# Pair 0's first layer in plain fp32, an earlier self weight, and new instruction sequences, in a four-layer graph network on 8 cores

## The chip, the cores and the metric

The kernel runs on the 8 cores of one Trainium2 chip. Each core takes 16 of the 128 graphs, as 8 pairs, and no data goes between cores. The metric is the device time of the slowest core, in microseconds.

## What is computed

For each graph (128 nodes, 256 features, an own 128x128 adjacency matrix with few entries) four layers follow one another, each with a residual around it:

```
h = max(layernorm(x), 0)
x = x + L0(h)   # relu(h @ Wself + (adj @ h / max(deg, 1e-6)) @ Wagg), deg = row sums of adj
h = max(layernorm(x), 0)
x = x + L1(h)   # softmax over nodes of sum(scores(q, k) * adj), times v
h = max(layernorm(x), 0)
x = x + L2(h)   # three graph convolutions with biases, relu after the first two
h = max(layernorm(x), 0)
x = x + L3(h)   # relu of 3 hops of attention diffusion, each with its weight
```

## The kernel before

Two graphs make a pair, and a step works on a pair `j` (0 to 7), or on one graph `g` (0 or 1) of it. Every engine runs a list of steps that is written out as a table: `TENSOR`, `SCALAR`, `VECTOR` and `GPSIMD`. An entry such as `sage_y/3.4` is step `sage_y` of pair 3 in PSUM bank 4. Each engine works its table strictly in order and waits on semaphores, so the place of an entry decides what is queued behind a wait. The tables interleave the pairs: while one pair is in layer 3, others are in layer 0 or 1.

Products with weights need fp32 precision. They are made from operands that are split into a high and a low half in fp32r: ScalarE copies the high half, VectorE subtracts it for the low one, and `product` issues three fp32r matmuls (lines 965, 966, 967), low weight half, low activation half, and both high halves. Transposes (`turn...`, `trans`, lines 983, 1001, 1185), adjacency products with raw data (`near1`, `near2`, `adj_k`, lines 1129 and 1141) and small ones are plain fp32.

The first layer of pair `j` goes so. `stats`, `moments` and `rstd` give mean and inverse deviation of each node. `z` is x minus the mean, times the inverse deviation, times the degree (the degree is taken out again later, since relu commutes with a positive factor). `turn0` transposes z on TensorE, ScalarE takes relu of it as high half, VectorE the low half. `sage_y` is that times `w_agg`; ScalarE and VectorE copy it out in two halves, times 1/degree. `self0` and `self1` are that times `w_self` for graph 0 and 1, and stay open in their banks; `sage0` and `sage1` add the product of the transposed adjacency and `sage_y` there. ScalarE takes relu times 1/degree into `sage_relu`, and GpSimd adds it to x (`x1`).

Pair 0 has steps of its own (`turn_first`, `first_stats` and so on, and `split_first` for the two halves of `w_agg`), one graph at a time, because everything else waits for it. The PE runs `WARM_UP` = 20 transposes of the identity matrix first, and `FILL` gives further ones ahead of some steps (line 945).

Loads: SyncE issues x of pair 0 (two halves), adjT of pair 0, x of pair 1, adjT of pair 1, `w1` (the self weight), x and adj of pair 2, and so on. ScalarE issues adj of pair 0 and `w0` (the aggregate weight). The row sums that give the degree are taken on VectorE (`degree`), for the pairs in `DEGREE_BY_TENSOR` by TensorE from adjT (`node_deg`, line 992).

Of the kernel before, what the change touches and what calls it, by code (L numbers as in the profile page):

```python
# [5 lines left out]
F32 = mybir.dt.float32  # L6
# [9 lines left out]
WARM_UP = 20  # L16
FILL = {("turn_first", 1): 9, ("node_deg", 1): 2, ("sage_y", 0): 2, ("sage0", 0): 0}
# [6 lines left out]
DEGREE_BY_TENSOR = (1,)  # L24
# [40 lines left out]
    turn0/6 turn1/3 split_att/0 sage0/5 scale0/7 qkv0/2 qkv1/2 sage_y/6 adj_hi/7 split/5 scale2/0 turn0/7 qkv1/3
    near1/0 qkv0/3 turn1/4 sage0/6 softmax/2 sage1/6 split/6 hid1/0 sage_y/7 scale2/1 qkv0/4 qkv1/4 softmax/3 near2/0
    turn1/5 near1/1 hid2/0 sage1/7 hid2_hi/0 qkv0/5 sage0/7 scale2/2 split/7 qkv1/5 softmax/4 turn1/6 near1/2 hid1/1
    supp3/0 near2/1 scale2/3 qkv1/6 hid2/1 hid2_hi/1 qkv0/6 near1/3 hid1/2 softmax/5 split/8 supp3/1 near2/2 scale3/0
    turn1/7 turn3/0 scale2/4 softmax/6 hid2/2 hid1/3 hid2_hi/2 near1/4 near2/3 qkv0/7 scale3/1 qkv1/7 diff_y1/0
    supp3/2 scale2/5 hid2/3 hid2_hi/3 hid1/4 near1/5 turn3/1 diff_y0/0 scale2/6 near2/4 hid1/5 supp3/3 att_rows/0  # L70
    exponent/0 near1/6 softmax/7 transition/0 trans/0 near2/5 hid2/4 hid2_hi/4 diff_y0/1 diff_y1/1 scale3/2 supp3/4
# [1230 lines left out]
```

## Time and profile before

| | us |
|---|---|
| median of 3 runs | 183.56 |
| the runs | 182.41, 183.56, 183.85 |
| the profiled execution | 183.48 |
| its span on the slowest core (core 1) | 181.5 |
| its other cores | 180.1 to 180.8 |
| PE busy on core 1 | 174.6 |

The time of an execution is about 2.0 us longer than the span from the first to the last instruction on the slowest core. PE is TensorE's matmuls, PEld its weight loads, DVE is VectorE, ACT ScalarE, POOL GpSimd and SP SyncE. A core whose PE is always busy ends sooner only if work is taken from PE, if PE starts real work sooner, or if its clock is higher.

### The profile page before, as it was taken

How to read it: one execution, taken by the hardware profiler on the slowest of the kernel's cores; microseconds unless marked ns; L12 is line 12 of the kernel's file. 1: busy time of each engine (PE TensorE's matmuls, PEld its weight loads, DVE VectorE, ACT ScalarE, POOL GpSimd, SP SyncE). 2: the span in 40 equal slices, each digit the busy share in tenths (PEclk: the TensorE clock that was granted, in tenths of full speed). 3: DMA queues.
4: the chain of work that ended last, by engine and by line, in shares of the span. 5: the costliest groups of instructions: out<-in, count | busy, mean ns of one | idle time of the engine just before them, and what ended most of it. 6: DMA issues, size and time to landing. Idle time of an engine off the chain costs nothing.

```text
span 181.5 us, 4277 instructions; the slowest of 8 cores (180.1 to 181.5 us)
## 1 busy us (share of the span) xinstructions
PE 174.6 (96%) x1407; PEld 173.1 (95%) x1407; DVE 141.3 (78%) x479; ACT 118.9 (65%) x282; POOL 89.5 (49%) x162
## 2 busy tenths in 40 slices
PE   6699999999999999999999999999999999999993
PEld 6599998999999999999999999999999999999992
DVE  2597998998989797999995977885656964875563
ACT  3238788668776749578859577696865476478610
POOL 2255878837647448616353207281073208963052
PEclk9969999999999999999999999999999999999999
DMA  6899991000000000000000000000001101003013
GB/s 156 243 290 327 359 240 69 2 4 0 4 2 0 0 4 0 2 4 0 0 2 4 0 4 0 0 4 0 2 4 59 58 4 60 0 4 116 0 58 116
DMA packets 5636, 9.96 MB, mean 55 GB/s; under 512 B 752, under 2 KB 2416, under 8 KB 5616
## 3 DMA queue, kind: packets, MB, share of 16 engines
q1 hardware_dynamic: 5328, 9.31, 16.3%
q10 hardware_dynamic: 288, 0.39, 0.7%
q8 instruction: 11, 0.18, 0.4%
q14 instruction: 9, 0.07, 0.1%
HBM read 7.61 MB, written 2.10 MB: 53 GB/s over the span
## 4 chain that ended last, share of the span: by engine, by line
PE 85%; POOL 4%; DMA 3%; DVE 3%; ACT 1%; issue 1%; ACTq 0%; POOLq 0%; DVEq 0%
PE bank L965 22%; PE bank L966 22%; PE bank L967 22%; PE bank L1129 8%; PE bank L983 5%; DMA qkv_s<-in_packed_dram 3%; PE bank L1141 2%; POOL given L432 1%; POOL rstd L397 1%; PE bank L1185 1%; PE bank L1163 1%; ACT z_s L533 1%; PE bank L945 1%; PE bank L1148 0%; PE bank L1154 0%
## 5 line engine op out<-in xcount | busy, mean ns | idle before, releaser
L391 POOL TENSOR_SCALAR var_eps<-mean_var 128x2 f32<-128x2 f32 x30 | 7.0, 234 | 52.5 <-DVE mean_var L697 51.8
L965 PE MATMUL bank<-w_hop_lo,hT_hi_s 128*128 128x256 f32 (+1 forms) x96 | 27.8, 290 | 0.0
L966 PE MATMUL bank<-w_hop_hi,hT_lo_s 128*128 128x256 f32 (+1 forms) x96 | 27.0, 281 | 0.0
L967 PE MATMUL bank<-w_hop_hi,hT_hi_s 128*128 128x256 f32 (+1 forms) x96 | 27.0, 281 | 0.0
L397 POOL TENSOR_TENSOR rstd<-var_eps,minus_half 128x2 f32<-128x2 f32 x30 | 22.9, 764 | 0.7
L689 DVE BATCH_NORM_STATS2 stats<-given 128x6 f32<-128x256 f32 x60 | 22.1, 410 | 0.5 <-POOL given L432 0.3
L533 ACT ACTIVATE z_s<-given,shift,rstd 128x256 f32<-128x256 f32 x32 | 17.5, 601 | 3.1 <-POOL shift L411 3.1
L965 PEld LDWEIGHTS bank<-w_hop_lo,hT_hi_s 128*128 128x128 f32 x96 | 18.1, 189 | 0.1
L966 PEld LDWEIGHTS bank<-w_hop_hi,hT_lo_s 128*128 128x128 f32 x96 | 18.2, 190 | 0.0
L967 PEld LDWEIGHTS bank<-w_hop_hi,hT_hi_s 128*128 128x128 f32 x96 | 18.1, 188 | 0.0
L454 POOL TENSOR_TENSOR given<-floored_s,given 128x512 f32<-128x512 f32 x7 | 9.0, 1289 | 17.9 <-DVE floored_s L902 17.9
L773 DVE TENSOR_TENSOR near_lo_s<-bank,near_hi_s 128x512 fp32r<-128x512 f32 x16 | 10.8, 683 | 4.6 <-ACT near_hi_s L505 4.6
L983 PE MATMUL bank<-ident,z_s 128*128 128x128 f32 x92 | 13.7, 273 | 0.1
L505 ACT ACTIVATE near_hi_s<-bank 128x512 fp32r<-128x512 f32 x16 | 9.4, 593 | 6.5 <-PE bank L1129 6.5
L432 POOL TENSOR_TENSOR given<-sage_relu_s,given 128x512 f32<-128x512 f32 x8 | 10.3, 1292 | 4.5 <-ACT sage_relu_s L559 4.5
L781 DVE SCALAR_TENSOR_TENSOR hT_lo_s<-bank,hT_hi_s 128x512 fp32r<-128x512 f32 x16 | 10.8, 677 | 2.0 <-ACT hT_hi_s L505 2.0
L505 ACT ACTIVATE hT_hi_s<-bank 128x512 fp32r<-128x512 f32 x16 | 9.6, 597 | 3.1 <-PE bank L983 2.5
L965 PE MATMUL bank<-w_qkv_lo,hT_hi_s 128*128 128x384 f32 x32 | 11.3, 353 | 0.0
L983 PEld LDWEIGHTS bank<-ident,z_s 128*128 128x128 f32 x92 | 10.6, 141 | 0.5 <-issue 0.3
L902 DVE TENSOR_TENSOR floored_s<-bank,minus_bias_diff 128x256 f32<-128x256 f32 x16 | 6.7, 422 | 5.4 <-PE bank L967 5.3
L966 PE MATMUL bank<-w_qkv_hi,hT_lo_s 128*128 128x384 f32 x32 | 10.8, 337 | 0.0
L967 PE MATMUL bank<-w_qkv_hi,hT_hi_s 128*128 128x384 f32 x32 | 10.8, 337 | 0.0
(169 smaller groups left out, 667.1 us busy)
## 6 DMA issues: line engine op xcount, KB each, us to landing
given<-in_packed_dram SPq DMA_DIRECT2D x4, 512.0 KB, 10.2
out_dram<-given SPq DMA_DIRECT2D x7, 256.0 KB, 2.0
z_s<-in_packed_dram SPq DMA_DIRECT2D x4, 256.0 KB, 10.9
given<-in_packed_dram SPq DMA_DIRECT2D x7, 128.0 KB, 6.3
given<-in_packed_dram SPq DMA_DIRECT2D x2, 384.0 KB, 7.8
hid_s<-in_packed_dram SPq DMA_DIRECT2D x2, 256.0 KB, 12.0
floored_s<-in_packed_dram SPq DMA_DIRECT2D x2, 256.0 KB, 10.7
qkv_s<-in_packed_dram SPq DMA_DIRECT2D x1, 384.0 KB, 8.5
```

Source lines behind the costliest of these rows:

```text
L397: nc.gpsimd.tensor_tensor(rstd[l][j][:], var_eps[l][j][:], minus_half[:], ALU.pow).then_inc(got[f"rstd{l}"], 1)
L432: nc.gpsimd.tensor_tensor(xs[j], sage_relu[j][:], xs[j], ALU.add).then_inc(got["x1"], 1)
L505: nc.scalar.activation(halves[j][0][:], view(held or step, j, *dims), func).then_inc(hi[step], 1)
L533: last = nc.scalar.activation(z[l][j][:, g, :], xs[j][:, g, :], func, bias=shift[l][j][:, g:g + 1], scale=factor[:, g:g + 1])
L689: last = nc.vector.bn_stats(stats[l][j][:, g, :], xs[j][:, g, :])
L773: nc.vector.tensor_tensor(l[:], view(held or step, j, *dims), h[:].bitcast(F32), ALU.subtract).then_inc(read[step], 1)
L781: nc.vector.scalar_tensor_tensor(l[:].rearrange("p a b c -> p (a b c)"), view(step, j, 2 * fc * P), 0.0, h[:].bitcast(F32).rearrange("p a ...
L965: nc.tensor.matmul(out_ap, lh, rl, start=start, stop=False, skip_group_check=True)
L966: nc.tensor.matmul(out_ap, ll, rh, start=False, stop=False, skip_group_check=True)
L967: return nc.tensor.matmul(out_ap, lh, rh, start=False, stop=stop, skip_group_check=True)
L983: last = nc.tensor.transpose(v[:, g, c, :], z[l][j][:, g, c * P:(c + 1) * P], ident[:])
L1129: last = nc.tensor.matmul(v[:, c, g, :], h[j][:, g, c * P:(c + 1) * P], adj_t_sb[j][:, g, :], start=True, stop=True)
```

## The change

Four things change.

- **Pair 0's first layer in plain fp32.** Its z is only x minus the mean. `turn_first` is copied out once (relu, fp32) and is multiplied by the raw `w0` and `w1` in single fp32 matmuls (`aggregate_first`, `self_first`), as soon as these have landed, and by raw adjT (`spread_first`). The inverse deviation comes in when ScalarE copies `sage_y` and the self products out, the degree when VectorE combines both (`combine`); ScalarE takes the relu after that in SBUF. The splits of `w_agg` and `w_self` stay, for pairs 1 to 7, and `split_first` goes.
- **Loads.** `w0` is the second load of SyncE and `w1` the fourth, ahead of x of pair 1; the second half of x of pair 0 is issued by ScalarE; adj of pair 0 is loaded among the last, and its degree is made by TensorE (`node_deg/0`).
- **Warm-up.** 8 plain matmuls of zeros take the place of 20 transposes, and start one memset earlier; the fills are 4 ahead of `sage_y/0` and 3 ahead of `turn0/1`.
- **Sequences.** All four tables are written anew.

```diff
-WARM_UP = 20
-FILL = {("turn_first", 1): 9, ("node_deg", 1): 2, ("sage_y", 0): 2, ("sage0", 0): 0}
+WARM_UP = 8
+FILL = {("sage_y", 0): 4, ("turn0", 1): 3, ("sage0", 0): 0}
-DEGREE_BY_TENSOR = (1,)
+DEGREE_BY_TENSOR = (0, 1)
 TENSOR = """
-    turn_first/0.4 turn_first/1.5 node_deg/1.0 sage_y/0.5 self1/0.3 turn0/1.6 self0/0.7 sage0/0 sage1/0 self0/1.5
-    turn0/2.1 sage_y/1.6 self1/1.7 sage_y/2.0 sage1/1 sage0/1 turn0/3.2 self0/2.1 self1/2.6 turn1/0.3 sage_y/3.4
+    turn_first/0.1 turn_first/1.3 node_deg/0.2 sage_y/0.7 node_deg/1.5 self0/0.3 self1/0.2 sage0/0.4 sage1/0.6
+    turn0/1.7 self1/1.0 turn0/2.2 sage_y/1.4 self0/1.5 self1/2.3 sage_y/2.1 turn0/3.7 self0/2.2 sage0/1 turn1/0.6
...
 SCALAR = """
-    split_first/0 turn_first/0 split_first/1 turn_first/1 split/1 adj_hi/0 adj_hi/1 sage_y/0 turn0/1 adj_hi/2 scale0/2
+    turn_first/0 split/0 adj_hi/0 turn_first/1 split/1 sage_y/0 self0/0 self1/0 sage0/0 turn0/1 sage1/0 scale0/2
...
-            for g in range(2):
-                sp.dma_start(xs[0][:, g, :], rows_of(f"x0{g}")).then_inc(x_first_landed[g], DMA_INC)
+            sp.dma_start(xs[0][:, 0, :], rows_of("x00")).then_inc(x_first_landed[0], DMA_INC)
+            load_weight(0)
             sp.dma_start(adj_t_sb[0].rearrange("p g m -> p (g m)"), rows_of("adjT0")
                          ).then_inc(adj_t_first_landed, DMA_INC)
+            load_weight(1)
             load_x(1)
             load_adj_t(1)
-            load_weight(1)
...
-            act.dma_start(adj_sb[0].rearrange("p g m -> p (g m)"), rows_of("adj0")
-                          ).then_inc(adj_first_landed, DMA_INC)
-            act.dma_start(stage[0], rows_of("w0")).then_inc(w_landed[0], DMA_INC)
+            act.dma_start(xs[0][:, 1, :], rows_of("x01")).then_inc(x_first_landed[1], DMA_INC)
...
+            def combine(g):
+                dve.wait_ge(mm[f"sage{g}"], 1)
+                dve.wait_ge(self_read[g], 1)
+                dve.wait_ge(got["deg_inv"], 1)
+                nc.vector.scalar_tensor_tensor(sage_relu[0][:, g, :], view(f"sage{g}", 0, feat), deg_inv[0][:, g:g + 1],
+                                               sage_relu[0][:, g, :], ALU.mult, ALU.add).then_inc(got["combined"], 1)
...
             def aggregate_first():
                 free_bank("sage_y", 0)
+                pe.wait_ge(w_landed[0], DMA_INC)
                 v = view("sage_y", 0, 2, feat)
                 for g in range(2):
                     pe.wait_ge(read["turn_first"], g + 1)
                     for c in range(fc):
-                        pe.wait_ge(w_first_lo, c + 1)
-                        last = product(v[:, g, :], pick(hT[0][0], g, c), pick(w_agg, c), start=c == 0, stop=c == fc - 1)
+                        last = nc.tensor.matmul(v[:, g, :], first_hT[:, g, c, :], w_stage[0][:, c, :],
+                                                start=c == 0, stop=c == fc - 1)
                 last.then_inc(mm["sage_y"], 1)
...
-            pe.wait_ge(const_made, 3)
-
-
+            pe.wait_ge(const_made, 1)
             for _ in range(WARM_UP):
-                nc.tensor.transpose(bank_of(*tensor_order[0])[:, 0:P], ident[:], ident[:])
+                nc.tensor.matmul(bank_of(*tensor_order[0])[:, 0:P], prob[0][:], prob[0][:], start=True, stop=True)
+            pe.wait_ge(const_made, 4)
```

**TensorE, from its first instruction on.** z0_s0 is z of pair 0, z0_s1 that of pair 1; qkv_s1 and z2_s1 are the buffers in which w0 and w1 land. Before:

```order
L1192 MATMUL bank4<-ident 128x128 x20
L1001 MATMUL bank4<-ident,z0_s0 128x128 x2
L945 MATMUL bank5<-ident 128x128 x9
L1001 MATMUL bank5<-ident,z0_s0 128x128 x2
L945 MATMUL bank0<-ident 128x128 x2
L992 MATMUL bank0<-minus_half,given_1 128x1 x2
L945 MATMUL bank5<-ident 128x128 x2
L965 MATMUL bank5<-w_agg_lo,hT0_hi_s0 128x256
L966 MATMUL bank5<-w_agg_hi,hT0_lo_s0 128x256
L967 MATMUL bank5<-w_agg_hi,hT0_hi_s0 128x256
```

The same place now, up to the first product of pair 1:

```order
L1232 MATMUL bank1<-prob_s0 128x128 x8
L1024 MATMUL bank1<-ident,z0_s0 128x128 x2
L1024 MATMUL bank3<-ident,z0_s0 128x128 x2
L1015 MATMUL bank2<-minus_half,given_0 128x1 x2
L966 MATMUL bank7<-ident 128x128 x4
L1034 MATMUL bank7<-qkv_s1,sage_relu_s1 128x256 x4
L1015 MATMUL bank5<-minus_half,given_1 128x1 x2
L1044 MATMUL bank3<-z2_s1,sage_relu_s1 128x256 x2
L1044 MATMUL bank2<-z2_s1,sage_relu_s1 128x256 x2
L1051 MATMUL bank4<-z1_s1,given_0 128x256
L1051 MATMUL bank6<-z1_s1,given_0 128x256
L966 MATMUL bank7<-ident 128x128 x3
```

The 30 fp32r products of pair 0's first layer, which stood in a row with `turn0/1` among them, are 10 plain matmuls, all ahead of `turn0/1`, and the wait for adjT of pair 1 (`given_1` in line 1015) stands between `sage_y/0` and the self products.

**VectorE around z of pair 1 (z0_s1), before,** with the semaphores waited for:

```order
L766 RECIPROCAL deg_inv<-deg_floor 128x2 [waits deg_floor]
L721 TENSOR_TENSOR rstd_deg<-rstd0,deg_floor 128x1 [waits deg_floor,first_rstd]
L714 TENSOR_SCALAR var_eps0<-mean_var0 128x1 [waits first_moments]
L727 TENSOR_SCALAR z0_s1<-given_1,mean_var0,rstd_deg 128x256 [waits first_rstd_deg]
L653 TENSOR_TENSOR w_self_lo<-z2_s1,w_self_hi 128x512 [waits w_hi]
L689 BN_STATS stats0<-given_2 128x6 [waits given_landed2]
```

The same place now, to the low half of pair 1's transposes (hT0_lo_s1):

```order
L706 BN_STATS stats0<-given_2 128x6 [waits given_landed2]
L706 BN_STATS stats0<-given_2 128x6
L738 TENSOR_TENSOR rstd_deg<-rstd0,deg_floor 128x1 [waits deg_floor,first_rstd]
L714 BN_AGGR mean_var0<-stats0 128x2 [waits stats0]
L714 BN_AGGR mean_var0<-stats0 128x2
L738 TENSOR_TENSOR rstd_deg<-rstd0,deg_floor 128x1 [waits deg_floor,first_rstd]
L756 TENSOR_SCALAR z0_s1<-given_1,mean_var0,rstd_deg 128x256 [waits first_rstd_deg] x2
L745 SCALAR_TENSOR_TENSOR sage_relu_s0<-bank4,deg_inv,sage_relu_s0 128x256 [waits deg_inv,self_read0,sage0_mm]
L776 TENSOR_REDUCE deg<-given_2 128x2 [waits given_landed2]
L745 SCALAR_TENSOR_TENSOR sage_relu_s0<-bank6,deg_inv,sage_relu_s0 128x256 [waits deg_inv,self_read1,sage1_mm]
L785 TENSOR_SCALAR deg_floor<-deg 128x2 [waits deg]
L788 RECIPROCAL deg_inv<-deg_floor 128x2 [waits deg_floor]
```

z of pair 1 now stands behind the statistics of pair 2, and behind it, ahead of pair 1's low half, stand the two combines of pair 0.

**VectorE at its end** (floored_s1 and given_7 are pair 7's). Before:

```order
L902 TENSOR_TENSOR floored_s1<-bank2,minus_bias_diff 128x256
L911 TENSOR_TENSOR given_7<-floored_s1,given_7 128x256
L902 TENSOR_TENSOR floored_s1<-bank3,minus_bias_diff 128x256
L911 TENSOR_TENSOR given_7<-floored_s1,given_7 128x256
L140 UNCONDITIONAL_BRANCH
```

Now:

```order
L795 TENSOR_TENSOR diff_lo_s1<-bank4,diff_hi_s1 128x512
L924 TENSOR_TENSOR floored_s1<-bank6,minus_bias_diff 128x256
L924 TENSOR_TENSOR floored_s1<-bank7,minus_bias_diff 128x256
L933 TENSOR_TENSOR given_7<-floored_s1,given_7 128x256 x2
L139 UNCONDITIONAL_BRANCH
```

The last two output additions have moved behind both floorings.

## Rows read from the trace of the kernel before

**Rows 1.** Stages of core 1: length, busy time (instructions) of each engine, PEclk, DMA share, GB/s.

```profile
9.00:18.00 9.00, 8.64 (x59) 8.47 (x60) 7.87 (x32) 5.35 (x13) 4.83 (x10) 0.81 0.95 307
27.00:160.00 133.00, 132.77 (x1090) 132.01 (x1089) 109.15 (x364) 93.94 (x222) 68.27 (x123) 1.00 0.03 10
160.00:178.40 18.40, 18.40 (x156) 18.19 (x155) 11.14 (x41) 10.00 (x29) 6.98 (x6) 1.00 0.12 44
```

**Rows 2.** Cores of the profiled execution.

```profile
core 1: 181.5 us, clock 0.991
...
core 5: 180.8 us, clock 1.000
core 6: 180.2 us, clock 0.999
```

**Rows 3.** PE of core 1: start, length, line, count, idle time before.

```profile
9.27 0.45 PE L1001 MATMUL bank<-ident,z_s 128*128 128x128 f32 x2 [1.89 <-DVE z_s L727]
10.99 0.56 PE L965 MATMUL bank<-w_agg_lo,hT_hi_s 128*128 128x256 f32 x1
...
16.98 0.60 PE L983 MATMUL bank<-ident,z_s 128*128 128x128 f32 x4
```

**Rows 4.** PE of core 6, the same columns.

```profile
1.55 4.40 PE L1192 MATMUL bank<-ident 128*128 128x128 f32 x20 [1.55 <-POOL ident L380]
...
6.22 1.15 PE L945 MATMUL bank<-ident 128*128 128x128 f32 x9
8.24 0.44 PE L1001 MATMUL bank<-ident,z_s 128*128 128x128 f32 x2 [0.88 <-DVE z_s L727]
...
9.80 0.36 PE L965 MATMUL bank<-w_agg_lo,hT_hi_s 128*128 128x256 f32 x1
...
15.39 0.60 PE L983 MATMUL bank<-ident,z_s 128*128 128x128 f32 x4
```

**Rows 5.** DVE of core 6 in its first microseconds.

```profile
3.50 0.43 DVE L704 BATCH_NORM_STATS2 stats<-given 128x6 f32<-128x256 f32 x1 [3.50 <-DMA given<-in_packed_dram]
...
4.16 0.17 DVE L709 BATCH_NORM_AGGREGATE mean_var<-stats 128x2 f32<-128x6 f32 x1
...
7.77 0.41 DVE L727 TENSOR_SCALAR z_s<-given,mean_var,rstd_deg 128x256 f32<-128x256 f32 x1
...
12.90 0.86 DVE L791 SCALAR_TENSOR_TENSOR sage_y_lo_s<-bank,deg_inv,sage_y_hi_s 128x256 fp32r<-128x256 f32 x2
13.67 0.68 DVE L740 SCALAR_TENSOR_TENSOR hT_lo_s<-bank,hT_hi_s 128x512 fp32r<-128x512 f32 x1
```

**Rows 6.** DMA issues of core 6 (issued at 1.16, 2.1, 2.6, 3.5): KB, us to landing.

```profile
qkv_s<-in_packed_dram ACTq DMA_DIRECT2D x1, 256.0 KB, 4.9
...
given<-in_packed_dram SPq DMA_DIRECT2D x1, 256.0 KB, 5.8
...
given<-in_packed_dram SPq DMA_DIRECT2D x1, 128.0 KB, 6.1
...
given<-in_packed_dram SPq DMA_DIRECT2D x1, 384.0 KB, 6.8
```

**Rows 7.** PE of core 6: plain fp32 of 128 columns, then fp32r of 256.

```profile
73.10 1.06 PE L1129 MATMUL bank<-given,hid_s 128*128 128x128 f32 x8
73.92 0.36 PE L965 MATMUL bank<-w_gcn_lo,near_hi_s 128*128 128x256 f32 x1
74.12 0.28 PE L966 MATMUL bank<-w_gcn_hi,near_lo_s 128*128 128x256 f32 x1
74.24 0.29 PE L967 MATMUL bank<-w_gcn_hi,near_hi_s 128*128 128x256 f32 x1
```

**Rows 8.** DVE of core 1 at its end.

```profile
178.44 0.42 DVE L902 TENSOR_TENSOR floored_s<-bank,minus_bias_diff 128x256 f32<-128x256 f32 x1
178.96 0.43 DVE L911 TENSOR_TENSOR given<-floored_s,given 128x256 f32<-128x256 f32 x1
```

**Rows 9.** ACT of core 6: the high half of a weight.

```profile
9.56 0.63 ACT L490 ACTIVATE w_self_hi<-z_s 128x512 fp32r<-128x512 f32 x1 [0.47 <-DMA z_s<-in_packed_dram]
```

More of the change, by code:

```diff
@@ L65 @@
[L65 to L69, printed above, removed]
@@ L109 @@
-    y0/7 diffuse1/7 y1/7
+    first_stats/0 first_moments/0 first_stats/1 first_moments/1 first_var/0 first_scale/0 first_scale/1 degree_inv/0
+    first_var/1 split/0 split/1 first_stats/2 first_stats/3 first_moments/2 first_moments/3 first_var/2 degree_inv/1
+    first_var/3 stats0/2 first_factor/2 moments0/2 first_factor/3 first_scale/2 first_scale/3 combine/0 degree/2
+    combine/1 degree_inv/2 turn0/1 stats0/3 degree/3 moments0/3 degree_inv/3 stats1/0 turn0/2 moments1/0 degree/4
+    stats0/4 stats0/5 sage_y/1 scale1/0 moments0/4 degree/5 turn0/3 split/2 moments0/5 degree_inv/4 degree_inv/5
@@ L543, in adj_hi, with sage_y_first, self_first, do @@
                 return do
+            def sage_y_first():
+                act.wait_ge(mm["sage_y"], 1)
+                act.wait_ge(got["first_rstd"], 2)
+                v = view("sage_y", 0, 2, feat)
+                for g in range(2):
+                    last = nc.scalar.activation(first_y[:, g, :], v[:, g, :], ACT.Copy, scale=rstd[0][0][:, g:g + 1])
+                last.then_inc(read["sage_y"], 1)
+            def self_first(step, g):
+                def do(_):
+                    act.wait_ge(self_mm[g], 1)
+                    act.wait_ge(got["first_rstd"], 2)
+                    nc.scalar.activation(sage_relu[0][:, g, :], view(step, 0, feat), ACT.Copy,
+                                         scale=rstd[0][0][:, g:g + 1]).then_inc(self_read[g], 1)
+                return do
             def sage_y_hi(j):
+                if j == 0:
+                    return sage_y_first()
                 act.wait_ge(mm["sage_y"], j + 1)
@@ L1009, in aggregate_first, with self_first, spread_first @@
                     for c in range(fc):
-                        pe.wait_ge(w_first_lo, c + 1)
-                        last = product(v[:, g, :], pick(hT[0][0], g, c), pick(w_agg, c), start=c == 0, stop=c == fc - 1)
+                        last = nc.tensor.matmul(v[:, g, :], first_hT[:, g, c, :], w_stage[0][:, c, :],
+                                                start=c == 0, stop=c == fc - 1)
                 last.then_inc(mm["sage_y"], 1)
+            def self_first(step, g):
+                free_bank(step, 0)
+                pe.wait_ge(w_landed[1], DMA_INC)
+                pe.wait_ge(read["turn_first"], g + 1)
+                v = view(step, 0, feat)
+                for c in range(fc):
+                    last = nc.tensor.matmul(v, first_hT[:, g, c, :], w_stage[1][:, c, :], start=c == 0, stop=c == fc - 1)
+                last.then_inc(self_mm[g], 1)
+            def spread_first(step, g):
+                free_bank(step, 0)
+                pe.wait_ge(adj_t_first_landed, DMA_INC)
+                pe.wait_ge(read["sage_y"], 1)
+                nc.tensor.matmul(view(step, 0, feat), adj_t_sb[0][:, g, :], first_y[:, g, :],
+                                 start=True, stop=True).then_inc(mm[step], 1)
             def aggregate(j):
@@ L1099, in do @@
                 def do(j):
+                    if j == 0:
+                        return self_first(step, g)
                     free_bank(step, j)
                     weight_split(step, j)
[L1102 to L1105 removed]
+                    pe.wait_ge(read["turn0"], j)
                     v = view(step, j, feat)
```

231 lines of the change are left out of this document (116 added, 115 removed).

## The prediction

> **What bounds the kernel now.** I read the stages first, then the cores, then the starts of two cores. From 27 us on PE is busy 132.77 of 133 us, and without a break from 160 us to its end at 178.4 [rows 1]. No wait is left in the body that an order could remove, so the time is the moment at which PE comes into unbroken work, plus the work. The end is the same sum for all cores, so the start decides: core 6 issues its first product at 9.80 and ends at 180.2; core 1 issues it at 10.99, at half clock, and ends at 181.5 [rows 2 to 4]. Core 1's PE stood idle 1.89 us ahead of 9.27, and its granted clock is 0.81 over 9 to 18 us, against 1.00 on core 6 [rows 1, 3]: it went to 1.2 GHz for part of that stage. At the transposes of pair 2 core 1 stands at 16.98, core 6 at 15.39 [rows 3, 4]: 1.6 us, most of which is the difference of 1.3 us at the end. I use these transposes (`turn0/2`) as the waypoint: up to there both orders have done the same on PE, all of pair 0's first layer, `turn0/1` and one self product of pair 1.
>
> **The PE work that changes.** 30 fp32r matmuls of 256 columns at a pace of 0.12 us [rows 7] are 3.6 us. Their 10 plain fp32 ones aren't in the trace with 256 columns. The nearest row has 128 columns, in two records each: 8 records from 73.10 to 73.92 [rows 7], so 0.205 us for one matmul. With twice the columns one costs between 0.24 us (each of its two passes paced like an fp32r one) and 0.41 us (double). I take 0.41, since a transpose too takes as long as its columns say; 10 are 4.1 us, +0.5 us, and -1.2 us at the other end. This stands inside the start, where it is not added to the end but to the path below. One thing in the body changes for certain: after a plain fp32 group the first fp32r matmul takes 0.20 us to the next, not 0.12 [rows 7]. The table before has 56 such passages, the new one 52: 4 x 0.08 = -0.3 us. Counting is by the two tables.
>
> **The new start, worked on core 6.** The first half of x lands at 3.45, so VectorE goes 3.50, statistics 0.43, moments 0.17, the same for the second half, then the variance and two scalings of 0.41, which start 0.33 apart [rows 5]. The factor is gone, and with it the wait for GpSimd's power. z of graph 0 is there at about 5.3, z of graph 1 at about 5.65 (before: 5.88 and 8.2). Of the loads: counted on both queues, x of pair 1 was complete at 1,024 KB and landed at 2.1 + 5.8 = 7.9; now it is complete at 1,152 KB. adjT of pair 1 landed at 8.7 with 1,152 KB and now has 1,280; x and adj of pair 2 landed at 10.3 with 1,792 KB and now has 1,664 [rows 6]. At the 307 GB/s of rows 1, 128 KB are 0.4 us: x of pair 1 lands at 8.3, adjT of pair 1 at 9.1, pair 2 at 9.9. w0 landed at 6.1 with its queue in competition; now it lands at 5.3 (512 KB in all), adjT of pair 0 near 6.1, w1 near 7.2. ScalarE: `turn_first/0` 5.8 to 6.2, the split of w0 0.63, adjT some 0.4, `turn_first/1` to 7.4 [rows 9]. PE: transposes to 6.1, `node_deg/0` to 6.7, fills to 7.1, `sage_y/0` 7.1 to 8.9, then it waits for adjT of pair 1; `node_deg/1` to 9.5, four self matmuls to 11.2, two sage matmuls to 12.0. VectorE meanwhile: splits to 8.8, statistics of pair 1 to 9.9, those of pair 2, z of pair 1 done at 12.65. `turn0/1` runs to 13.1. Now comes **the new wait**: PE's next step, `self1/1`, needs the low half of pair 1, and ahead of it on VectorE stand combine 0, degree of pair 2, combine 1 and its floor and inverse (12.65 + 0.4 + 0.35 + 0.4 + 0.35 = 14.15), then 0.68 for the low half [rows 5]: 14.8. PE stands 1.7 us. After `self1/1` the waypoint comes at 15.5 (scale0/2 on ScalarE is due at the same time), against 15.39. The earlier start of 2.7 us is paid back: PE gets to the end of pair 0 sooner and finds pair 1, which is bound by its load and by VectorE, where it was. **On a core at full clock: +0.1 us.**
>
> **The clock.** Core 6's 20 warm-up transposes take 0.22 us each from 1.55 on, its 9 fills from 6.22 on 0.13 [rows 4]: it is at 1.2 GHz for most of the warm-up, and at 2.4 GHz by the fills. In the new order 8 matmuls of zeros at twice 0.205 = 0.41 us run from 1.0 to 4.3, and PE is idle from 4.3 to 5.3, which the longer warm-up covered. I expect some cores to reach 2.4 GHz only after `sage_y/0` has begun. If a core comes up at 10.4, `sage_y/0` ends near 10.8 instead of 8.9, the sage matmuls at 13.9, and combine, low half and `self1/1` hang on them; the waypoint is then at 17.0. That is core 1's 16.98. The metric is the slowest of 8, so I take such a core: **+0.1 us against the profiled execution**, in place of the 1.89 us stall that cost core 1 its clock. The Trainium skill, in TensorE: Matmul & The Clock Gate, Part 4, says that transposes don't count as busy for the clock as matmuls do. By that rule real matmuls would bring the clock up where transposes don't; the trace differs from it, since the pace on core 6 doubles with transposes alone.
>
> **The end.** The last flooring now goes ahead of both additions. Before, the last addition ended 0.43 us after 178.96, PE at 178.40 [rows 1, 8]. Now the addition of graph 0 starts about 0.35 us after the last flooring begins and that of graph 1 another 0.35 later, at PE's end + 0.75 instead of + 0.56: +0.2 us. The output transfers follow at the same distance.
>
> **Sum,** against the execution's own 183.48 us: start +0.1, passages -0.3, end +0.2, the rest of the body 0: **183.5 us**. The profiled execution lies 0.1 us under the median of the three runs, so I compare with 183.56 directly: no change. 1% (1.8 us) is about what a measurement can tell from no change.
>
> **Rivals.**
>
> *A, every core is at full clock from pair 0 on.* The matmuls of the warm-up are long and a gap of 1.0 us may not matter: core 6 had a gap of 0.88 us ahead of its second transposes and stayed up [rows 2, 4]. Then the slowest core is like the slowest undisturbed one before, core 5 with 180.8 [rows 2]: 180.8 + 0.1 - 0.3 + 0.2 + 2.0 = 182.8; with core 6 as the measure 182.2. If the plain matmuls cost 0.24 us and VectorE, which loses 1 us or more of work up to the waypoint (the low half of `sage_y`, 0.86, that of `turn_first`, about as much, and a degree sum, less two combines) [rows 5], comes to the low half 1 us sooner, 181.3. The Trainium skill's rule above would point here too. 0.33, of which 0.18 under 181.7.
>
> *B, the slow side: the new wait of 1.7 us at 13.1 to 14.8 costs the clock.* Core 1 lost it after 1.89 us idle [rows 3], and this one comes on every core, whatever the load does. Core 1 stood 1.6 us behind core 6 after it [rows 3, 4]. It adds to a start as late as forecast, for the cores that come up late: 183.5 + 1.6 = 185.1. It decides when the wait grows over about 1.9 us, for example by a late x of pair 2, which VectorE waits for ahead of z of pair 1. 0.14.
>
> *C, the new tables leave waits in the body.* The old ones leave 0.23 us in 133 [rows 1], so there is nothing to gain and only something to lose. VectorE has 24 us of slack there, but a low half late by 0.3 us at each of 8 pairs is 2.4 us: 185.9. 0.08.
>
> *D, the fp32 path doesn't start sooner,* because w0 lands late: as the second load of one queue it could take as long as x of pair 1 did, landing at 7.9. Then `sage_y/0` is at 9.7, as in the clock case, and the time 183.5 again; this costs nothing beyond the forecast, and is held in it.
>
> **Chances and range.** Forecast (with D) 0.45, A 0.33, B 0.14, C 0.08. The forecast's own range is 182.7 to 184.4. The range for 8 in 10 takes in most of A and the near part of B: 181.3 to 185.3. Faster by over 1% (under 181.7): 0.18 from A, 0.02 from the forecast, 0.20. Slower by over 1% (over 185.4): 0.07 of C, 0.05 of B and 0.01 of the forecast, 0.13. Within: 0.67.
>
> **What the changed profile would show.** z of pair 0 at 5.3 and 5.65, first fp32 matmul of `sage_y/0` between 6.5 and 7.5, at 0.41 us each at full clock. x of pair 1 used no earlier than 8.2. An idle time of PE of 1.2 to 1.9 us ahead of the first `w_self_lo` product of pair 1, released by VectorE. The transposes of pair 2 at 15.3 to 17.2, spread by when each core's clock comes up. Over 27 to 160 us PE busy over 132.5. I would be wrong if that wait isn't there, if all cores pass the waypoint before 15, or if the body shows idle time over 1 us.

## The result: 0.7% slower, with a late core in most executions

The changed kernel takes 184.83 us, the kernel before 182.72 (medians of 20 runs each). The ratio is 1.0067, with an interval of 1.0045 to 1.0088. The medians lie further apart (1.2%) than the ratio says: 12 of the 20 runs of the kernel before are at 182.2 to 182.8 us and 7 at 183.5 to 184.0, and its median falls among the first. Three executions in a slower state (204.72 us before; 186.02 and 186.70 us of the changed kernel) are in the medians and in the counts of cores below, but in none of the ratios, and the table of the experiments leaves such executions out of its columns on cores. The forecast was 183.5 against 183.56, no change. The profiled execution of the changed kernel took 183.41 us, 2.0 us of it outside the span of its slowest core.

The cores of that execution, which answer to [rows 2]:

```profile
core 0: 181.2 us, clock 0.999
core 1: 181.4 us, clock 0.991
core 2: 181.0 us, clock 1.000
core 3: 179.7 us, clock 0.996
...
core 6: 179.4 us, clock 0.996
```

Five cores end at 179.2 to 179.7, which is 0.5 to 1.0 us ahead of core 6 before (180.2); three end at 181.0 to 181.4. Over the 20 runs the median core is at 180.35 us, but the slowest of eight has a median of 182.9. One core in seven is over 182 (22 of 160), and 16 of the 20 executions have at least one such core. Most cores gained a little, and the metric takes the one that didn't.

TensorE's (PE's) timeline of core 6 (start, length, line, count, idle time before), as [rows 4]:

```profile
0.98 3.47 PE L1232 MATMUL bank<-prob_s 128*128 128x128 f32 x16 [0.98 <-POOL prob_s L381]
5.27 0.63 PE L1024 MATMUL bank<-ident,z_s 128*128 128x128 f32 x4 [0.82 <-DVE z_s L752]
...
6.95 1.89 PE L1034 MATMUL bank<-qkv_s,sage_relu_s 128*128 128x256 f32 x8
...
9.15 1.97 PE L1044 MATMUL bank<-z_s,sage_relu_s 128*128 128x256 f32 x8
10.96 1.03 PE L1051 MATMUL bank<-z_s,given 128*128 128x256 f32 x4
...
12.15 0.60 PE L1006 MATMUL bank<-ident,z_s 128*128 128x128 f32 x4
14.31 0.35 PE L988 MATMUL bank<-w_self_lo,hT_hi_s 128*128 128x256 f32 x1 [1.56 <-DVE hT_lo_s L762]
...
15.18 0.63 PE L1006 MATMUL bank<-ident,z_s 128*128 128x128 f32 x4
```

L1034 is `sage_y/0` in plain fp32, L1044 the self products and L1051 the two aggregations; each matmul has two records. The next to last row shows the new wait ahead of `self1/1`; the last is the waypoint `turn0/2`. Now core 0, which ended 1.8 us later:

```profile
5.43 1.08 PE L1024 MATMUL bank<-ident,z_s 128*128 128x128 f32 x4 [0.67 <-DVE z_s L752]
7.91 3.03 PE L1034 MATMUL bank<-qkv_s,sage_relu_s 128*128 128x256 f32 x8
11.14 1.97 PE L1044 MATMUL bank<-z_s,sage_relu_s 128*128 128x256 f32 x8
14.14 0.60 PE L1006 MATMUL bank<-ident,z_s 128*128 128x128 f32 x4
16.24 0.35 PE L988 MATMUL bank<-w_self_lo,hT_hi_s 128*128 128x256 f32 x1 [1.50 <-DVE hT_lo_s L762]
17.03 0.60 PE L1006 MATMUL bank<-ident,z_s 128*128 128x128 f32 x4
```

The same four transposes take 1.08 us in place of 0.63, and the same `sage_y/0` takes 3.03 in place of 1.89: this core is still at 1.2 GHz, and comes up within `sage_y/0`. All that follows hangs on it, and the waypoint is 1.85 us later. The granted clock doesn't tell this: core 0's mean is 0.999, and it reads 1.00 in every microsecond up to 19 us, though the transposes take nearly twice their time. The length of a known group does tell it.

Core 2 is like core 0. Core 1, the slowest, is late in another way:

```profile
4.96 0.63 PE L1024 MATMUL bank<-ident,z_s 128*128 128x128 f32 x4 [0.29 <-DVE z_s L752]
6.71 0.61 PE L1015 MATMUL bank<-minus_half,given 128*128 128x1 f32 x4 [1.13 <-DMA given<-in_packed_dram]
...
7.65 3.42 PE L1034 MATMUL bank<-qkv_s,sage_relu_s 128*128 128x256 f32 x8
```

Its transposes took 0.63 us, so it was at full clock at 4.96. Then PE waited 1.13 us for adjT of pair 0, and the clock was lost again: the granted clock is 0.50 from 8 to 11 us, and nearly all of `sage_y/0` is at half clock. Its waypoint is at 17.32. So there are two kinds of late core in the same execution: one that comes up late, and one that comes up and falls again. A wait of this length doesn't always do it: core 2 of after_again (below) waited 1.17 us at the same place and stayed up.

Core 1 by stages, as [rows 1], and VectorE's end on core 4, as [rows 8]:

```profile
9.00:18.00 9.00, 7.50 (x40) 6.48 (x40) 7.69 (x31) 4.74 (x12) 4.86 (x11) 0.87 0.99 277
27.00:160.00 133.00, 133.00 (x1096) 132.59 (x1095) 108.39 (x368) 95.21 (x227) 62.92 (x119) 1.00 0.04 12
```

```profile
175.43 0.78 DVE L924 TENSOR_TENSOR floored_s<-bank,minus_bias_diff 128x256 f32<-128x256 f32 x2 [0.74 <-PE bank L990]
...
176.12 0.75 DVE L933 TENSOR_TENSOR given<-floored_s,given 128x256 f32<-128x256 f32 x2
```

PE is busy 133.00 of 133 us. From the waypoint to the start of the last product (L990) the changed kernel takes 160.3 to 160.4 us on every core (core 6: 15.18 to 175.61; core 0: 17.03 to 177.32), the kernel before 161.0 to 161.4: 0.8 us less. From that start to the end of the span it takes 3.7 to 3.9 us, against 3.4 to 3.7 before: 0.3 us more. w0, which [rows 6] had with 4.9 us from issue to landing, now takes 3.8 (core 0):

```profile
qkv_s<-in_packed_dram SPq DMA_DIRECT2D x1, 256.0 KB, 3.8
```

### The profile page after: what moved, and what is told of

It reads as the page before. It is cut to its first block, busy times and chain, and to the rows that moved or that the text cites. A ratio compares the mean times of both kernels' runs of the same rounds, so it can differ in the third digit from the quotient of the medians.

```text
span 181.4 us, 4244 instructions; the slowest of 8 cores (179.2 to 181.4 us)
## 1 busy us (share of the span) xinstructions
PE 174.0 (96%) x1391; PEld 171.7 (95%) x1391; DVE 138.4 (76%) x473; ACT 120.1 (66%) x283; POOL 88.1 (49%) x162
## 4 chain that ended last, share of the span: by engine, by line
PE 94%; DMA 3%; DVE 1%; SPq 0%; issue 0%; ACT 0%; DVEq 0%
PE bank L988 24%; PE bank L990 23%; PE bank L989 23%; PE bank L1171 8%; PE bank L1006 6%; DMA given<-in_packed_dram 3%; PE bank L1183 2%; PE bank L1034 2%; PE bank L1044 1%; PE bank L1205 1%; PE bank L1227 1%; PE bank L1015 1%; PE bank L1196 0%; PE bank L1190 0%; PE bank L1051 0%; PE bank L966 0%
## 5 line engine op out<-in xcount | busy, mean ns | idle before, releaser
L395 POOL TENSOR_SCALAR var_eps<-mean_var 128x2 f32<-128x2 f32 x30 | 8.2, 274 | 60.8 <-DVE mean_var L714 60.1
L990 PE MATMUL bank<-w_hop_hi,hT_hi_s 128*128 128x256 f32 (+1 forms) x96 | 27.0, 281 | 0.0
L401 POOL TENSOR_TENSOR rstd<-var_eps,minus_half 128x2 f32<-128x2 f32 x30 | 21.8, 728 | 0.7
L990 PEld LDWEIGHTS bank<-w_hop_hi,hT_hi_s 128*128 128x128 f32 x96 | 18.1, 188 | 0.0
L990 PE MATMUL bank<-w_qkv_hi,hT_hi_s 128*128 128x384 f32 x32 | 10.8, 336 | 0.0
L451 POOL TENSOR_TENSOR given<-given,bias_diff 128x512 f32<-128x512 f32 x8 | 10.2, 1294 | 0.0
```

The lines of the kernel that those rows point to most:

```text
L401: nc.gpsimd.tensor_tensor(rstd[l][j][:], var_eps[l][j][:], minus_half[:], ALU.pow).then_inc(got[f"rstd{l}"], 1)
L990: return nc.tensor.matmul(out_ap, lh, rh, start=False, stop=stop, skip_group_check=True)
```

## The experiments

Each kernel was timed in five rounds beside the kernel before; its ratio is to that. The kernels named warm12_ have a warm-up of 12 and the change of the second column. The groups ran on different chips (after_again, after_warm12 and before_warm10 on one; warm12_gap, _both, _tail and before_warm26 on another; after_warm16, after_ident14, warm12_loads and _pe on a third; warm12_best on a fourth), so that across groups only ratios can be set side by side.

| kernel | change | median us | ratio (95%) | median core | cores over 182 us |
|---|---|---|---|---|---|
| after_again | none | 184.91 | 1.0062 (1.0027 to 1.0097) | 181.25 | 26% |
| after_warm12 | warm-up 12 | 183.57 | 0.9975 (0.9947 to 1.0003) | 180.4 | 0% |
| after_warm16 | warm-up 16 | 184.63 | 1.0074 (1.0046 to 1.0103) | 180.8 | 46% |
| after_ident14 | 14 transposes as warm-up | 184.06 | 1.0039 (1.0009 to 1.0068) | 180.7 | 10% |
| before_warm10 | before, warm-up 10 | 184.63 | 1.0056 (1.0028 to 1.0084) | 181.9 | 46% |
| before_warm26 | before, warm-up 26 | 183.03 | 0.9983 (0.9959 to 1.0006) | 180.7 | 0% |
| warm12_loads | w1 behind pair 1 | 184.69 | 1.0098 (1.0059 to 1.0137) | 181.9 | 33% |
| warm12_gap | evictions earlier | 186.52 | 1.0183 (1.0152 to 1.0215) | 183.8 | 96% |
| warm12_both | the same, and old end | 186.77 | 1.0179 (1.0144 to 1.0214) | 183.85 | 98% |
| warm12_tail | old end on VectorE | 183.77 | 1.0014 (0.9987 to 1.0042) | 180.3 | 3% |
| warm12_pe | products under the wait | 183.15 | 1.0003 (0.9984 to 1.0023) | 180.5 | 1% |
| warm12_best | that, and two more | 184.53 | 1.0086 (1.0056 to 1.0116) | 181.0 | 12% |

The kernel before, run along with each group, had a median core of 180.3 to 180.7 and 1 to 8% of its cores over 182.

### The length of the warm-up

My theory: the warm-up of 8 ends at 4.4 to 4.8 us, up to 0.8 us ahead of the first transposes, and this leaves some core of eight at 1.2 GHz.

> The changed kernel as it is, as the measure for the others. Theory 1 (the clock): most cores end at 179.2 to 179.7 us, sooner than before's 180.1, but in each execution one or more of the 8 come to 2.4 GHz late and end at 181 to 184; ratio to before 1.003 to 1.012. Theory 2 (the new wait of 1.5 us ahead of pair 1's self product costs the time): all cores end equally late, above 181.

The repeated kernel gave 1.0062, and a worse picture: cores 4 and 7 at 182.9 and 182.4. Core 4:

```profile
0.98 3.78 PE L1232 MATMUL bank<-prob_s 128*128 128x128 f32 x16 [0.98 <-POOL prob_s L381]
5.07 1.09 PE L1024 MATMUL bank<-ident,z_s 128*128 128x128 f32 x4 [0.30 <-DVE z_s L752]
...
8.63 3.62 PE L1034 MATMUL bank<-qkv_s,sage_relu_s 128*128 128x256 f32 x8
...
12.76 2.22 PE L1044 MATMUL bank<-z_s,sage_relu_s 128*128 128x256 f32 x8
```

All of `sage_y/0` is at half clock, as is the beginning of the self products; this core stood at the waypoint at 18.91. The idle time ahead of its transposes is only 0.30 us, less than core 6's 0.82 above: the length of the gap alone doesn't decide for one core.

```diff
-WARM_UP = 8
+WARM_UP = 12
```

> 12 warm-up matmuls in place of 8; nothing else. Theory 1 (the idle time between warm-up and z keeps some cores at 1.2 GHz): the warm-up now ends near 6 us at 1.2 GHz, at or after z (5.1 to 5.4), every core is up by about 8 us, the late cores are gone (no span over 181.5), and the time falls by 1 to 2 us against the changed kernel, though the transposes start up to 0.8 us later. Theory 2 (the new wait decides): the time rises by 0 to 0.5 us.

0.9975, with none of 88 cores over 182 where 26% were, in the same group: the loss of 0.9% is gone. Core 4 of this kernel:

```profile
0.98 5.49 PE L1232 MATMUL bank<-prob_s 128*128 128x128 f32 x24 [0.98 <-POOL prob_s L381]
6.26 0.94 PE L1024 MATMUL bank<-ident,z_s 128*128 128x128 f32 x4
...
8.29 1.89 PE L1034 MATMUL bank<-qkv_s,sage_relu_s 128*128 128x256 f32 x8
```

No idle time ahead of the transposes, and `sage_y/0` at full clock on all eight cores, even on this one, which came up last.

```diff
-WARM_UP = 20
+WARM_UP = 10
```

> The kernel before with 10 warm-up transposes in place of 20; they end near 3.7 us, 2.2 us ahead of the first transposes of z. Theory 1: some cores come up late here too, slower than before by 0.5 to 2 us, with single cores 1 us or more behind the rest. Theory 2: unchanged within 0.3 us, since PE does no less work.

The same loss can be made in the kernel before, without any of the fp32 layer: 1.0056, 46% of the cores over 182. Its core 2 stands idle 2.34 us after the warm-up, and its fp32r products go at 0.21 us, half clock, up to 15.9 us. Its granted clock reads 1.00 all the while.

```diff
-WARM_UP = 20
+WARM_UP = 26
```

> The kernel before with 26 warm-up transposes in place of 20 (1.4 us more at their pace of 0.23). Theory 1 (the kernel before also loses its clock at times in the 1.9 us of idle time ahead of its second turn_first, and a longer warm-up leaves less of it): ratio 0.994 to 0.999, fewer cores over 182 us. If it gains as much as the changed kernel gained from its own longer warm-up (1.0062 to 0.9975, 0.9%), the warm-up and not the fp32 layer carries the difference between the kernels. Rival (its warm-up is long enough; the loss on a core comes from elsewhere): 0.999 to 1.002.

In the other direction the kernel before gains at most 0.4% (0.9983, interval 0.9959 to 1.0006): its 20 were nearly enough.

```diff
-WARM_UP = 8
+WARM_UP = 16
```

> The changed kernel with 16 plain matmuls of warm-up in place of 8. Theory 1 (idle time between warm-up and first transposes leaves a core at half clock): with 16 no core has such idle time, but the warm-up ends at about 7.3 us at half clock (0.23 us a record) and 5.3 to 6.5 where the clock rises in it, so turn_first starts up to 1.1 us later than with 12 on some cores: ratio 0.997 to 1.001, no core over 182.5 us. Rival (what is lost comes from elsewhere, such as the 0.5 to 1.1 us waits for adjT1 ahead of node_deg/1): the share of cores over 182 us stays at the level of 12, and the median core is later by the longer warm-up: 1.001 to 1.004.

The theory's price was wrong (1.0074 in place of 0.997 to 1.001). No core is late in `sage_y/0`, but three cores are at half clock later on. Core 4:

```profile
0.98 6.63 PE L1232 MATMUL bank<-prob_s 128*128 128x128 f32 x32 [0.98 <-POOL prob_s L381]
...
8.72 1.89 PE L1034 MATMUL bank<-qkv_s,sage_relu_s 128*128 128x256 f32 x8
...
16.29 0.36 PE L988 MATMUL bank<-w_self_lo,hT_hi_s 128*128 128x256 f32 x1 [1.71 <-DVE hT_lo_s L762]
...
17.16 1.09 PE L1006 MATMUL bank<-ident,z_s 128*128 128x128 f32 x4
```

The transposes at the waypoint take 1.09 us, not 0.60: the clock fell after the new wait. That is rival B of the prediction, at a wait of 1.71 us, where it was 1.50 to 1.63 in the changed kernel's first profile and no core fell behind it. The warm-up lasts up to 7.6 us and moves everything behind it, and ScalarE's ReLU of pair 0, which stands ahead of its half of `turn0/1`, now runs into it (14.52 to 14.94, the transposes being ready at 14.58). Three of eight cores fell here.

> The changed kernel with 14 transposes of the identity (from 1.55 us on, 0.23 to 0.24 us each, so to 4.9 us) in place of 8 plain matmuls of zeros (0.98 to 4.76 us). Theory 1 (only idle time counts, the kind of warm-up does not): the same as the changed kernel, 1.004 to 1.009, with the idle time ahead of turn_first 0.4 to 0.6 us. Rival (transposes do not count as activity for the clock: the Trainium skill, TensorE: Matmul & The Clock Gate, Part 4): the clock stays at half until after the first fp32 products on every core, the first sage_y/0 takes 3.6 us on all of them, and the ratio is 1.012 or more.

```diff
-WARM_UP = 8
+WARM_UP = 14
-pe.wait_ge(const_made, 1)
+pe.wait_ge(const_made, 3)
-nc.tensor.matmul(bank_of(*tensor_order[0])[:, 0:P], prob[0][:], prob[0][:], start=True, stop=True)
+nc.tensor.transpose(bank_of(*tensor_order[0])[:, 0:P], ident[:], ident[:])
```

Transposes of the zeros themselves were planned and have no result, so the identity is transposed, which is ready later: the warm-up runs from 1.66 to 4.91 us. Six of eight cores did `sage_y/0` at full clock. Core 4:

```profile
1.66 3.23 PE L1232 MATMUL bank<-ident 128*128 128x128 f32 x14 [1.66 <-POOL minus_half L386]
5.80 0.63 PE L1024 MATMUL bank<-ident,z_s 128*128 128x128 f32 x4 [0.91 <-DVE z_s L752]
...
7.31 1.89 PE L1034 MATMUL bank<-qkv_s,sage_relu_s 128*128 128x256 f32 x8
```

So the kind of warm-up makes no difference that these runs show; nothing but transposes had run on this core when it did L1024 at full clock, 0.63 us where cores at half clock take 1.08. By the rule of the Trainium skill (TensorE: Matmul & The Clock Gate, Part 4), that transposes don't count as busy for the clock, no core should have come up before `sage_y/0`. The trace differs.

### The place of w1

```diff
-            load_weight(1)
             load_x(1)
             load_adj_t(1)
+            load_weight(1)
```

> The changed kernel with a warm-up of 12 and the self weight (256 KB) loaded behind x and adjT of pair 1 again, as in the kernel before. Theory 1 (the place of this load only trades waits): TensorE's waits for adjT1 ahead of node_deg/1 (0.15 to 1.0 us) go, a wait for w_self ahead of self0/0 takes their place, and the ratio stays 0.996 to 0.999. Rival (the load ahead of x of pair 1 is what makes pair 1 late): first_stats/2 starts at 8.5 us in place of 9.6, turn0/2 0.5 to 1 us sooner, ratio 0.992 to 0.995.

Both expectations were wrong: it costs 1.2% (1.0098 against the 0.9975 of after_warm12, which ran in another group). DVE (VectorE) of core 0:

```profile
10.42 0.69 DVE L675 TENSOR_TENSOR w_self_lo<-z_s,w_self_hi 128x512 fp32r<-128x512 f32 x1 [1.86 <-ACT w_self_hi L492]
11.03 0.75 DVE L721 BATCH_NORM_STATS2 stats<-given 128x6 f32<-128x256 f32 x2
...
13.30 0.74 DVE L756 TENSOR_SCALAR z_s<-given,mean_var,rstd_deg 128x256 f32<-128x256 f32 x2
```

The statistics of pair 1 stand behind the split of w1 on VectorE. When w1 lands late they wait with it (VectorE stands 1.86 us for its high half), however early x is there: z of pair 1 is done at 14.0, not at 12.65 as on core 0 of after_warm12. The wait ahead of `self1/1` is 1.70 to 1.71 us on all eight cores, and four go to half clock at the waypoint or right behind it, as three did in the run with 16. The earlier load is thus worth about 1.2% with these sequences.

### The wait ahead of `self1/1`

```diff
 VECTOR ... first_scale/3
-combine/0 degree/2 combine/1 degree_inv/2 turn0/1 stats0/3
+turn0/1 combine/0 degree/2 combine/1 degree_inv/2 stats0/3
 SCALAR ... self1/0
-sage0/0 turn0/1 sage1/0 scale0/2
+turn0/1 sage0/0 sage1/0 scale0/2
```

> The changed kernel with a warm-up of 12, and with the evictions of turn0 of pair 1 (low half on VectorE, high half on ScalarE) put ahead of combine/0, degree/2 and combine/1, and of sage0/0, so that TensorE need not wait 1.5 to 1.6 us for hT_lo_s ahead of self1/1. Theory 1 (that wait stands on every core's path; the body after it has no idle time): the wait falls to under 0.6 us, turn0/2 starts at 14.2 to 14.7 on cores at full clock (15.1 to 15.5 in the changed kernel), and every core ends 0.8 to 1.2 us sooner: median core 179.3 or less against 180.2 to 180.4, ratio to the kernel before 0.990 to 0.994 where the longer warm-up alone gave 0.9975. Rival (a wait is only replaced): TensorE then waits the same time one step later, for xn of pair 2 or for the combines, turn0/2 stays at 15 or more and the ratio stays 0.996 to 0.999.

> A warm-up of 12 with both the earlier evictions of turn0 of pair 1 and the old order of the end, as the version that should beat both kernels. Theory 1: the gains add, ratio 0.988 to 0.993, median core about 179.1. Rival (what the start gains is given back in the body): 0.996 to 0.998 as with the longer warm-up alone.

Both are 1.8% slower. PE of core 4 in warm12_gap waits twice, in this list of its waits (us in total, times, longest):

```profile
PE bank L1006 <- ACT z_s L531: 2.0, 1, 2.0
PE bank L988 <- DVE hT_lo_s L762: 1.5, 1, 1.5
```

The wait of 1.5 us stayed, and in this run VectorE stood idle for 2.0 us ahead of its low half. The wait isn't VectorE's queue but a chain: transposes 0.60, high half 0.60 on ScalarE, low half 0.69 on VectorE, one behind the other. And a second one of 2.0 us came, as z of pair 2 stood behind the ReLUs, which now waited for the combines. After it `turn0/2` is at half clock or falls there, on all eight cores: fp32r products at 0.21 us for about 3 us or more.

```diff
-FILL = {("sage_y", 0): 4, ("turn0", 1): 3, ("sage0", 0): 0}
+FILL = {("sage_y", 0): 4, ("turn0", 1): 1, ("sage0", 0): 0}
 TENSOR ... self1/0
-sage0/0 sage1/0 turn0/1 self1/1
+turn0/1 sage0/0 sage1/0 self1/1
 VECTOR
-combine/0 degree/2 combine/1 degree_inv/2 turn0/1
+degree/2 degree_inv/2 turn0/1 combine/0 combine/1
 SCALAR
-sage0/0 turn0/1 sage1/0 scale0/2
+turn0/1 scale0/2 sage0/0 sage1/0
```

> The changed kernel with a warm-up of 12 and the transposes of pair 1 (turn0/1) put ahead of sage0/0 and sage1/0 on TensorE, with scale0/2 ahead of the two ReLUs on ScalarE, and degree/2, degree_inv/2, turn0/1 ahead of the combines on VectorE; one fill ahead of turn0/1 in place of three. Theory 1 (the 1.5 us that TensorE waits for hT_lo_s is the time of the chain transposes, 0.60 us high half on ScalarE, 0.69 us low half on VectorE, which no order of the evictions shortens, but the 0.9 us of the two aggregations can stand under it): the wait falls to 0.5 to 0.8 us, turn0/2 starts at 14.5 to 15.4 where it started at 15.1 to 16.3, and every core ends 0.5 to 0.8 us sooner: ratio to the kernel before 0.993 to 0.996 against 0.9975. Rival (the start gives it back: z of pair 2 or the combines come late, as when the evictions were put ahead of the combines): 1.00 or above, with a wait of over 1 us ahead of turn0/2 and half clock after it.

The chain was taken for what it is, and 0.86 us of products were put under it. Core 4:

```profile
12.95 1.03 PE L1051 MATMUL bank<-z_s,given 128*128 128x256 f32 x4
14.61 0.36 PE L988 MATMUL bank<-w_self_lo,hT_hi_s 128*128 128x256 f32 x1 [0.64 <-DVE hT_lo_s L762]
...
18.74 0.36 PE L988 MATMUL bank<-w_self_lo,hT_hi_s 128*128 128x256 f32 x1 [0.60 <-DVE hT_lo_s L762]
```

The wait fell from 1.50 to 0.64 on every core, and no core fell in clock. But 0.60 came back at 18.74, where VectorE's low half of `turn0/2` stood behind the statistics of layer 1, which waited for the later ReLUs. The median core is at 180.5 as with the warm-up alone. The slowest core is nearer to it (median 181.15, against 181.6 for after_warm12), yet the ratio of 1.0003 is no better.

One thing more came of the shorter wait. Of 88 cores of after_warm12, 14 have a mean granted clock of 0.992 or less, as has core 7 of warm12_tail (0.986), which fell behind its wait of 1.71 us. Of the 96 cores of warm12_pe none has. This speaks for falls behind the new wait in executions that weren't traced, but doesn't prove them: core 3 of after_warm12 has 0.992 and lost its clock only after its last product, at the end of the span.

### The end

```diff
-diff_z/7 diffuse0/7 diffuse1/7 y0/7 y1/7
+diff_z/7 diffuse0/7 y0/7 diffuse1/7 y1/7
```

> The changed kernel with a warm-up of 12, and with VectorE's last five steps in the order of the kernel before (y0/7 between diffuse0/7 and diffuse1/7). Theory 1 (the prediction's size for the end): the last product to the end of the span takes 3.1 to 3.4 us as in the kernel before, against 3.3 to 3.6, so 0.2 us less on every core: ratio 0.996 to 0.998 against 0.9975 for the longer warm-up alone, which five rounds can hardly tell. The profile decides: the last eviction and floor start 0.1 to 0.2 us sooner after TensorE's last product. Rival (the new order of the end makes both last outputs leave together, and so one lands late, 2.4 to 2.6 us in place of 1.8 to 2.0, as on two or three cores of two executions): with the old order no core's last output takes over 2.2 us, and the ratio is 0.992 to 0.996.

With VectorE's old order the end grew, from 3.7 us after the last product's start to 3.9 or more: PE's table now has `hop_b/7` ahead of both last diffusions, both floorings can go at once, and an addition between them only delays the second. Late landings don't come from the new order of the end either, as the rival had it: the last output took 2.6 us on core 0 here and on core 3 of after_warm12, and 1.8 to 1.9 on core 5 of both.

```diff
 TENSOR (on top of warm12_pe)
-hop_a/7 hop_b/7 diffuse0/7 diffuse1/7
+hop_a/7 diffuse0/7 hop_b/7 diffuse1/7
 VECTOR
-moments0/3 degree_inv/3 stats1/0 turn0/2 moments1/0
+moments0/3 turn0/2 degree_inv/3 stats1/0 moments1/0
-diffuse0/7 diffuse1/7 y0/7 y1/7
+diffuse0/7 y0/7 diffuse1/7 y1/7
```

> The changed kernel with a warm-up of 12, the transposes of turn0/1 ahead of the two aggregations of pair 0 (as in the run with that order, where 0.6 us came back as a wait ahead of self1/2 because VectorE's low half of turn0/2 stood behind the statistics of layer 1), the low half of turn0/2 now ahead of degree_inv/3 and stats1/0 on VectorE, and the end in the order of the kernel before on both engines (diffuse0/7 ahead of hop_b/7, y0/7 ahead of diffuse1/7). Theory 1 (each of these waits is on every core's path, the body has no slack to give them back to): no wait over 0.3 us ahead of self1/2 and the last product to the end of the span 3.4 us in place of 3.7, so 0.6 and 0.3 us off a median core of 180.5: 179.6 us, ratio to the kernel before 0.993 to 0.997. Rival (the time moves to a later wait, since scale0/3 and the statistics of pair 3 come later by as much): ratio 0.999 to 1.003 with a wait after 19 us.

PE of core 4 at its end:

```profile
176.35 0.38 PE L988 MATMUL bank<-diff_lo_s,transT_hi_s 128*128 128x256 f32 x1 [0.41 <-DVE diff_lo_s L795]
...
177.75 0.28 PE L990 MATMUL bank<-diff_hi_s,transT_hi_s 128*128 128x256 f32 x1
```

The last product to the end is 3.35 us, 0.3 less as expected. But `diffuse0/7` comes too soon after `diff_z/7`, and PE waits for its low half; against core 4 of warm12_pe it is 0.4 us late up to there and 1.1 us late at the last product. At the start the 0.60 is gone at `self1/2`, and PE is busy 1.76 of 2 us between 22 and 24 us (it waits 0.2 us for z ahead of `turn1/0`). The rival had the mechanism, a wait that moves, but not its size: 1.0086 in place of 0.999 to 1.003. In the profiled execution some of that is the landing of the outputs: core 0, the slowest here (182.6), issued its last product at 177.44 and waited for one that took 3.0 us. No version beat both kernels by more than the measurement can tell, and the warm-up of 12 alone comes nearest.

## Why the prediction missed

- **The step that failed is the clock's term, +0.1 us.** It named one mechanism (PE idle after the shorter warm-up, some cores up only after `sage_y/0` has begun) but took a core that comes up at 10.4 us as the slowest. In the profiled execution the number held: cores 0, 1 and 2 stood at the waypoint at 17.03, 17.32 and 17.04, forecast 17.0, and that execution took 183.41 us, forecast 183.5. In part this was luck. That execution is the fourth fastest of 20, and its slowest core, core 1, had come up early and fallen again, which this term doesn't have. Other executions have later cores, as core 4 of after_again: 18.91 at the waypoint, 182.9 at the end. The median of the slowest core is 182.9 us, 1.5 above the profiled 181.4, so the term was about +1.6 for a median run. With the slowest of eight, a chance that one core has once in seven decides most runs (1 - (6/7)^8 = 0.71, if cores were independent; counted, 16 of 20). How the late cores divide into the two kinds is open: of the 22 over 182 us, 8 have a mean granted clock of 0.991 or less, as core 1 has, and 14 have 0.995 or more, as cores 0 and 2. Against it the kernel before was itself taken too slow: 183.56 for three runs, 182.72 for 20. The profiled execution, with core 1's stall [rows 3], is one of the 7 slower of its runs; whether the others had such a stall isn't on record.
- **The core at full clock, +0.1 at the waypoint.** 15.08 to 15.52 us, forecast 15.5, core 6 before 15.39 [rows 4]. The times were right: first transposes at 5.27, `sage_y/0` at 6.95 (forecast 7.1), the wait of 1.50 to 1.63 us (forecast 1.7), so that the start 2.85 us sooner (6.95 against 9.80) came to 0.2. But the wait's reason was wrong, and its size luck: the prediction took it from VectorE's queue ahead of the low half, and the chain of transposes, high half and low half gives 1.50 us by itself. On core 0 VectorE stood idle 0.35 us ahead of the low half; on the cores at full clock what stands ahead of the two halves added 0.13 us at most (1.63 against 1.50).
- **A plain fp32 matmul at 0.41.** Four of `sage_y/0` take 1.73 us to the next group, 0.43 each; four self products 1.81, 0.45 each. The high end of 0.24 to 0.41 was the right choice.
- **The body, -0.3.** It was -0.8. The 0.23 us of idle time that the kernel before had are in it; the 0.3 us for the passages is an estimate that no run tests, and the other 0.3 us I can't assign. Mis-sized, in favour of the change.
- **The end, +0.2.** It was +0.3. But VectorE's order, which was to cause it, saves 0.3 where it stands (warm12_tail); PE's `hop_b/7` ahead of both diffusions makes the end longer.
- **Rival A** described five of eight cores (179.2 to 179.7; its 182.8 stood for 180.8). It needed all eight. **Rival B** didn't occur in the changed kernel's profiled executions, where the wait was up to 1.70 us; in variants with about 1.7 us on all cores it took three or four of eight. A fall did occur there, but behind the earlier wait for adjT, on core 1. Whether rival B took part in the slowest of the untraced runs is open, and so is what decides which core comes up late.
- **C and D** didn't come: no idle time in the body, w0 in time.

## What to carry to other kernels

With a time that is the slowest of eight cores, cost a late core by how often it comes, not by the one that a profile shows; read it from the length of a known group, since a mean granted clock may hide it. See whether such a core came up late or came up and fell, since in these runs a longer warm-up took the first kind away, and the second was rarer with a shorter wait. When an edit shortens what keeps TensorE busy ahead of its first real work, or moves that work forward, tune the warm-up again, in both directions: 8 was too short, 12 the best of those tried, and 16 moved the queues into a longer wait. Before reordering around a wait, see whether it is a queue or a chain of latencies; only work put under it helps against a chain, and even that must not delay the next one.

## What the runs showed of the hardware

- Four warm-up matmuls decide 0.9%: 1.0062 with 8, 0.9975 with 12. Transposes served as well for bringing the clock up (1.0039, six of eight cores in time).
- A wait of 1.50 to 1.63 us at 13 to 18 us, with no second one behind it, cost no traced core its clock; of 20 cores with 1.69 to 1.71 us in the traces, eight went to half clock behind it (warm12_gap and warm12_both, with a second wait, not counted). At about 6 us a wait of only 1.13 us was followed by half clock on core 1 of the changed kernel, while core 6 of after_warm12 stood 1.73 us there and stayed up. The length of a wait alone doesn't decide.
- The last 128 KB outputs took 1.7 to 2.2 us to land on most cores and 2.4 to 3.0 on nine, in four of the traces and all among cores 0 to 3. This adds 1.0 to 1.8 us to a core's span with the same end of its engines (core 3 of after_warm12: last product 176.06, end 181.1; core 5: 175.90 and 179.6).
